# Four attention layers on one chip: order of convolutions in the third layer, and the sign of its row maxima

**Profile.** One profiled execution on the slowest core, in us unless ns is written; L12 is line 12 of the kernel. 1 busy time (PEld: TensorE's weight loads), 2 busy tenths in 40 slices (PEclk: granted clock), 3 DMA queues, 4 the chain that ended last, 5 costly groups with the idle time before them and its releaser, 6 DMA issues.

```text
span 370.8 us, 4603 instructions; the slowest of 8 cores (365.1 to 370.8 us)
## 1 busy us (share of the span) xinstructions
PE 337.0 (91%) x1776; PEld 231.3 (62%) x1776; DVE 219.3 (59%) x361; ACT 168.3 (45%) x301; POOL 156.4 (42%) x92
## 2 busy tenths in 40 slices
PE   0599999999999999998889998679999999999994
PEld 0379878788888787876568866544444545433331
DVE  0375679753746797635993376759867777701014
ACT  1043355420343464413883314354447657578820
POOL 0120356500003565000793341764645776698920
PEclk9969999999799999999989999999999999999999
DMA  7920000000000000000000024548200000000011
GB/s 100 301 117 2 1 0 2 1 2 0 0 2 0 2 1 1 2 0 0 2 0 0 2 73 98 142 112 204 58 1 2 0 1 2 0 3 1 2 57 57
DMA packets 6438, 12.48 MB, mean 34 GB/s; under 512 B 1584, under 2 KB 1776, under 8 KB 6416
## 3 DMA queue, kind: packets, MB, share of 16 engines
q1 hardware_dynamic: 5792, 11.11, 11.4%
q10 hardware_dynamic: 432, 0.67, 1.1%
q0 software_dynamic: 192, 0.39, 0.5%
HBM read 4.80 MB, written 1.05 MB: 16 GB/s over the span
## 4 chain that ended last, share of the span: by engine, by line
PE 71%; DVE 19%; DMA 4%; ACT 3%; issue 1%; ACTq 0%; POOL 0%
PE banks L364 30%; PE banks L643 9%; PE banks L654 8%; PE banks L615 5%; PE banks L491 4%; DVE row_max L1083 4%; PE banks L661 4%; DMA small<-in_small 4%; DVE half_max L1190 4%; DVE half_max L1178 4%; PE banks L440 3%; DVE full_max L1086 2%; DVE turned L1094 2%; PE banks L681 2%; ACT probs L781 2%; PE banks L390 1%
## 5 line engine op out<-in xcount | busy, mean ns | idle before, releaser
L1178 DVE TENSOR_REDUCE half_max<-banks 128x1 f32<-128x512 f32 x96 | 59.4, 681 | 19.8 <-PE banks L615 19.8
L364 PE MATMUL banks<-turned,v_hi 128*128 128x512 f32 x192 | 60.5, 396 | 0.0
L924 POOL TENSOR_TENSOR rden<-den,neg_one 128x1 f32<-128x1 f32 x24 | 13.0, 542 | 93.3 <-ACT probs L781 93.3
L643 PE MATMUL banks<-turned 97*128 97x512 f32 x128 | 48.3, 422 | 0.3 <-ACT h L882 0.3
L926 POOL TENSOR_TENSOR probs<-probs,rden 128x1024 f32<-128x1024 f32 x24 | 45.5, 1896 | 1.9
L615 PE MATMUL banks<-turned 96*128 96x512 f32 x96 | 39.7, 418 | 2.6 <-ACT probs3b L861 1.4
L643 PEld LDWEIGHTS banks<-turned 97*128 97x128 f32 x128 | 23.2, 188 | 27.9 <-issue 11.7
L781 ACT ACTIVATE probs<-banks,bias 128x1024 f32<-128x1024 f32 x24 | 26.8, 1117 | 29.0 <-DVE bias L1087 25.4
L364 PEld LDWEIGHTS banks<-turned,v_hi 128*128 128x128 f32 x192 | 35.1, 188 | 7.4 <-issue 0.7
L1094 DVE TENSOR_TENSOR turned<-banks,turned 128x512 fp32r<-128x512 f32 x48 | 30.9, 684 | 13.8 <-ACT turned L787 13.7
L364 PE MATMUL banks<-turned,v_lo 128*128 128x512 f32 x96 | 37.5, 391 | 0.0
(11 more groups left out here) (164 smaller groups left out, 628.5 us busy)
## 6 DMA issues: line engine op xcount, KB each, us to landing
raw<-in_w SPq DMA_DIRECT2D x4, 512.0 KB, 14.8
turned<-u_lo SPq DMA_DIRECT2D x24, 64.0 KB, 2.0
turned<-v_lo SPq DMA_DIRECT2D x12, 128.0 KB, 2.3
turned<-v_hi SPq DMA_DIRECT2D x12, 128.0 KB, 2.3
turned<-u_hi SPq DMA_DIRECT2D x18, 64.0 KB, 2.0
out<-xa SPq DMA_DIRECT2D x4, 256.0 KB, 2.5
raw<-in_w SPq DMA_DIRECT2D x1, 768.0 KB, 15.0
xa<-in_x ACTq DMA_DIRECT2D x1, 512.0 KB, 10.3
```

The source lines that it names most:

```text
L364: ins = mm(dst, lhs[i], rhs[j], start=first and n == 0, stop=last and n == 2)
L643: mm(dst, stacks[g][1][0:ST + 1, jt // TCH, hd, tile(jt % TCH)], stacks[g][0][0:ST + 1, ch, hd, :], start=True, stop=True).then_inc(ring3_ ...
L1178: nc.vector.tensor_reduce(half_max[:, n % 2, m // NCH, m % NCH:m % NCH + 1], max_bank(c), AX_X, ALU.max).then_inc(max3_done, 1)
```

**Starting point.**

| what | us |
|---|---|
| time, median of 3 runs (range) | 370.17 (369.88 to 370.48) |
| the profiled execution's own time | 372.63 |
| its span on the slowest core (core 4) | 370.8 |
| spans of all cores | 365.1 to 370.8 |
| TensorE busy in the span | 337.0 (91%) |
| VectorE busy | 219.3 (59%) |
| ScalarE busy | 168.3 (45%) |
| GpSimd busy | 156.4 (42%) |

**Computes.**

```python
def _L2_conv_ref(x, Wq, bq, Wk, bk, Wv, bv, gamma):
    ...
    q = jnp.einsum('dc,bcn->bnd', Wq, xf) + bq
    k = jnp.einsum('dc,bcn->bdn', Wk, xf) + bk[:, None]
    scores = jnp.einsum('bnd,bdm->bnm', q, k)
    atten = jax.nn.softmax(scores, axis=-1)
    v = jnp.einsum('dc,bcn->bdn', Wv, xf) + bv[:, None]
    res = jnp.einsum('bcj,bij->bci', v, atten)
    out = res.reshape(b, c, h, w) * gamma + x
    return out
```

**Patch.** In the third layer all four parts of queries and keys are convolved before any values, and the second part of the values is moved behind the scores of the first two tiles. On ScalarE and VectorE the second part of the values is taken out between the first and the second tile's exponentials and maxima. The row maximum of the third layer is written with its sign turned straight into the bias of the exponential, in place of a maximum and a multiplication by -1. The first two layers keep their steps.

```diff
@@ -516,14 +516,13 @@
                     convolve_values(l, 0)
                     convolve_values(l, 1)
                 else:
-                    convolve_u(l, 0)
-                    convolve_u(l, 1)
+                    for k in range(4):
+                        convolve_u(l, k)
                     convolve_values(l, 0)
-                    convolve_values(l, 1)
-                    convolve_u(l, 2)
-                    convolve_u(l, 3)
                 scores(l, 0)
                 scores(l, 1)
+                if l == 2:
+                    convolve_values(l, 1)
                 convolve_values(l, 2)
                 convolve_values(l, 3)
                 for it in range(2, NT):
@@ -797,13 +796,12 @@
                     split_values(l, 0)
                     split_values(l, 1)
                 else:
-                    split_u(l, 0)
-                    split_u(l, 1)
+                    for k in range(4):
+                        split_u(l, k)
                     split_values(l, 0)
+                exps(l, 0)
+                if l == 2:
                     split_values(l, 1)
-                    split_u(l, 2)
-                    split_u(l, 3)
-                exps(l, 0)
                 split_values(l, 2)
                 exps(l, 1)
                 split_values(l, 3)
@@ -1080,13 +1078,13 @@
 
                 at = slice(it, it + 1)
                 dve.wait_ge(s_made[l], it + 1)
-                link(nc.vector.tensor_reduce(row_max[:, at], pair(2 * (it % 2)), AX_X, ALU.max))
-                if l < 2:
+                if l == 2:
+                    nc.vector.tensor_reduce(bias[:, at], pair(2 * (it % 2)), AX_X, ALU.max, negate=True).then_inc(bias_set[l], 1)
+                else:
+                    link(nc.vector.tensor_reduce(row_max[:, at], pair(2 * (it % 2)), AX_X, ALU.max))
                     dve.wait_ge(t_made[l], it // 2 + 1)
                     link(tt(full_max[:, at], row_max[:, at], t_row[:, at], ALU.add))
                     stt(out=bias[:, at], in0=full_max[:, at], scalar=t_row[:, at], in1=neg_scale[:, :], op0=ALU.subtract, op1=ALU.mult).then_inc(bias_set[l], 1)
-                else:
-                    ts(bias[:, at], row_max[:, at], -1.0, None, ALU.mult).then_inc(bias_set[l], 1)
 
             def split_turned(l, it):
                 for half in range(NCH):
@@ -1110,13 +1108,12 @@
                     split_values(l, 0)
                     split_values(l, 1)
                 else:
-                    split_u(l, 0)
-                    split_u(l, 1)
+                    for k in range(4):
+                        split_u(l, k)
                     split_values(l, 0)
+                row_maximum(l, 0)
+                if l == 2:
                     split_values(l, 1)
-                    split_u(l, 2)
-                    split_u(l, 3)
-                row_maximum(l, 0)
                 row_maximum(l, 1)
                 split_values(l, 2)
                 if l < 2:
```

**Outcome.** Change in run time: -0.48%.

The changed kernel takes 369.81 us (median of 20 runs) beside 370.53 us for the kernel before in the same comparison; disturbed runs left out, the ratio is 0.9952 with a 95% interval of 0.9929 to 0.9975, that is 0.9 to 2.6 us less. The profiled execution took 371.03 us, with a span of 369.2 us on its slowest core, core 4, and 364.8 to 369.2 us on all cores.

A forecast was written before the change was run, and what follows sets the result against it. VectorE and GpSimd were taken to bind almost together in the third layer, with TensorE full behind the fifth turning. 0.5 + 5 x 0.12 = 1.1 us off 370.2 gave 369.1 us, range 368.0 to 370.1 us.

The forecast's parts named there:

- The first term: Third layer, up to the third row maximum: the new order makes that maximum start 0.5 us earlier, most of the gain given back.
- The second term: Third layer, from the third row maximum: five tiles save the 0.15 us negation, counted as 0.12 us each for little ScalarE slack.
- the milder rival: Third layer: ScalarE and GpSimd bind throughout, the gain shrinks to 0.5 us, 369.7 us; chance of the same time 0.26.
- The strongest way to a slower kernel: Fifth turning: the 0.54 clock stretch lengthens by 3.7 us, half lost, 370.9 us; chance of slower 0.07.

**Why the prediction was right.**

The forecast was 369.1 us, 1.1 us less than before, from a fifth turning of the third layer (the eight transposes of the fifth query tile's probabilities) that starts 1.1 us earlier. Measured: 369.81 us beside 370.53, a ratio of 0.9952 (0.9929 to 0.9975), 1.8 us less, and a fifth turning 1.13 us earlier (25.06 to 25.11 us after the layer's first matmul on the eight cores, instead of 26.24 to 26.33). The mechanism was right; that its two terms add up to the measured 1.1 us is luck, because their errors cancel.

**What bounds the stage.** The claim was that VectorE and GpSimd bind almost together in the third layer, and that TensorE is full behind the fifth turning. It held. From that turning to the fourth layer's first maxima, cores at full clock took 23.5 us before and after, so what the turning gains is passed on whole. That the two engines bind together is the main cause of the outcome: each half of the change frees one of them, and together they are worth more than the sum of the two. With the new order alone the turning started 0.12 us earlier and TensorE waited for VectorE, as before; the kernel took 371.41 us beside 371.92 (ratio 1.001, 0.998 to 1.004). With the turned sign alone it started 0.40 us earlier and on every core TensorE's waits ahead of the turnings ended on GpSimd, which works 2.47 us on each tile without a gap from its first one on; the kernel took 370.06 us (ratio 0.9972, 0.9944 to 0.9999). The parts give 0.52 us, the whole 1.13. By time the sign alone can't be told from the whole change; the turnings tell them apart. The order lets GpSimd begin its second tile earlier (16.05 us after the layer's first matmul before, 14.90 with the order alone, 14.52 with both), the sign lets VectorE do a tile in 2.33 us instead of 2.51. The prediction added the two as terms of a sum and didn't say that one needs the other.

**The first term, 0.5 us for the order at the third maximum, was too large.** It measured 0.33 us (14.31 instead of 14.64), and of that only 0.13 to 0.19 us is there when the order is changed alone. The mechanism was right: the first maximum came 2.45 us earlier (2.8 was forecast; VectorE subtracts the first values right ahead of it), and most of it was given back, because VectorE idled 1.76 us for the second values, which ScalarE copies after the first exponential. What the sum didn't have is the rest of the wait before the third maximum: the third scores stand behind values on TensorE that wait for that same subtraction, and VectorE idled another 0.51 us for them. When the second maximum went ahead of the second values and the third scores ahead of the last values, the third maximum started 1.72 us earlier and the turning another 1.08 us earlier. So the given-back part lay in the order around the second and third tile, not in the engines' work.

**The second term, five tiles of 0.12 us for the negation, was too small.** From the third maximum to the fifth turning the interval fell from 11.60 to 10.80 us, 0.16 us for each of five tiles, and in the later tiles 0.19 us. The instruction itself showed 0.15 us, but the subtraction behind it starts 1.13 us after the maximum where it took 1.32: the wait for the maximum's result before the small instruction goes too. The term had been cut because ScalarE has little slack; ScalarE's period fell with VectorE's, to 2.33 us. The two errors cancel: 0.5 + 0.6 against 0.33 + 0.80.

**GpSimd** was forecast not to bind and did not: its second tile started 1.53 us earlier (1.7 was forecast), and its fifth was divided 24.43 us after the layer's first matmul, 0.68 us ahead of the turning. So the milder rival, that ScalarE and GpSimd bind throughout and leave 0.5 us, didn't come about: VectorE still released the turning.

**The clock was a rival on the wrong side.** The strongest way to a slower kernel was that TensorE's granted clock, 0.54 for 3.7 us on the slowest core, right behind the stretch in which TensorE waits between the query tiles, would fall for longer. It went the other way in that stretch: before, four of eight cores had a clock below 1.00 between 184 and 197 us and came 0.4 to 1.5 us later to the fourth layer; after the change none had. That this is worth time to the kernel was shown apart from the change: two more matmuls a tile in the kernel before left the turning where it was, kept all eight cores at full clock there, and took 0.42% off (0.17 to 0.66%). The Trainium skill, page "TensorE: Matmul & The Clock Gate", section on the HAM clock gate, says that the clock is set by how busy the array has recently been; the run with more matmuls agrees, 0 cores below full clock instead of 4.

That the clock makes up the distance from the 1.13 us of the turning to the 1.8 us of the time isn't shown. The interval of the measurement, 0.9 to 2.6 us, holds both, and the changed kernel lost clock later: in its profile all eight cores are below full clock between 240 and 254 us (0.76 to 0.88; before, three of eight). Averaged over the eight cores of the two profiles, the way from the layer's first matmul to the fourth layer's first maxima is 1.62 us shorter (48.62 instead of 50.24), and the way from there to the end 0.22 us longer (156.15 instead of 155.93). Over the whole run the mean granted clock was 0.980 with the change and 0.983 before, each in the executions that its comparison uses; so a higher clock over the whole run isn't what the change brought.

Open: why the clock stays up in the third layer with the whole change, while with the order alone six cores lost it and with the sign alone four. TensorE's longest wait ahead of a turning was 0.9 us in the three kernels whose cores lost it and 0.7 us or less in the three whose cores didn't, but no run changed that wait alone. Open too is whether the change brings the lower clock between 240 and 254 us: the kernel with more matmuls has it on four cores of eight, so the share seems to vary, and one trace of each doesn't settle it.

**What to carry to other kernels.**

Where two engines end within a few tenths of a microsecond of each other in every round, count each half of a change by the engine that it doesn't relieve: alone, the halves here were worth 0.12 and 0.40 us, together 1.13. An early start is worth only what is left of it at the first point where the old order waits again, so follow it through the second and third round and not only to the first instruction that moved. A small instruction that waits for the result of the one ahead of it on the same engine costs more than its own time (0.19 us for one of 0.15), and folding it into its producer saves both. A clock that stays up in one stage can still be lost in the next one, so compare the clock of the whole run before counting it as a gain.

**What the runs showed of the hardware.**

The fall of TensorE's clock is priced here without any other change of the work: eight matmuls whose results nobody reads, two in each of the third layer's last four rounds, kept all eight cores at full clock there and made the kernel 0.42% faster (0.17 to 0.66%). The price of a fall depends on what stands behind it. At the lower level for some 3.3 us it delayed a core by 0.4 us where TensorE had a wait to give up (fall at the fourth turning), and by 1.5 us where TensorE was full behind it (fall at the fifth). The kernels with the order alone and with the sign alone show the same two prices, 0.3 to 0.5 us and 1.5 to 1.6 us. The time is that of the slowest of eight cores, so a delay that meets about half of them would be paid in nearly every execution; that is argued from one profile of each kernel and wasn't measured by itself.
